# New values kept dense: one product of 256 columns per half of the rows, into two banks of PSUM

**Trace summary.** How to read it: one execution, slowest core, us unless ns; L and a number is a source line. 1 busy time by engine, 2 the same in 40 slices (tenths; PEclk the granted TensorE clock), 3 DMA queues, 4 the chain that set the end, 5 groups by cost and what they waited for, 6 DMA issues and landing times. The chain is left out here.

```text
span 2337.5 us, 50119 instructions
## 1 busy us (share of the span) xinstructions
PE 2300.5 (98%) x15564; PEld 2092.3 (90%) x15564; DVE 1822.1 (78%) x3082; ACT 1242.8 (53%) x2424; POOL 491.6 (21%) x537
## 2 busy tenths in 40 slices
PE   5999999999999999999999999999999999999999
PEld 5887777777789999999999999999999998888877
DVE  6559898988637888888888888888888876676663
ACT  3334444444336777777777777777777761111120
POOL 0002222222102222222223222222223213231100
PEclk7999999999999999999999999999999999999999
DMA  9935656556667888888888898888888887656622
GB/s 342 289 126 110 114 109 128 109 109 128 121 202 259 293 300 304 304 303 307 305 299 294 301 308 298 300 304 308 299 291 301 303 307 250 240 197 217 214 72 108
DMA packets 693166, 553.58 MB, mean 237 GB/s; under 512 B 369300, under 2 KB 608180, under 8 KB 688500
## 3 DMA queue, kind: packets, MB, share of 16 engines
q1 hardware_dynamic: 650628, 409.66, 56.4%
q0 software_dynamic: 36864, 134.23, 16.8%
q10 hardware_dynamic: 5616, 8.93, 1.1%
HBM read 449.17 MB, written 101.40 MB: 236 GB/s over the span
## 5 line engine op out<-in xcount | busy, mean ns | idle before, releaser
L1387 PE MATMUL ps<-at_pt,at_v_raw 128*128 128x128 f32 x4096 | 541.0, 275 | 1.4 <-issue 1.4
L1466 DVE CUSTOM_DVE_ANT_0 at_sm<-ps,at_mask,at_factor 128x544 f32<-128x544 f32 x512 | 400.1, 781 | 161.9 <-PE ps L1353 135.8
L1387 PEld LDWEIGHTS ps<-at_pt,at_v_raw 128*128 128x128 f32 x4096 | 497.6, 192 | 1.8 <-issue 1.6
L1526 ACT ACTIVATE at_pt<-ps 128x512 f32<-128x512 f32 x512 | 305.8, 597 | 256.1 <-PE ps L1362 248.1
L1539 ACT ACTIVATE at_pr<-at_sm,at_nm 128x544 f32<-128x544 f32 x512 | 385.2, 752 | 47.8 <-DVE at_nm L1466 46.6
L1446 DVE TENSOR_TENSOR at_k_lo<-shared,at_k_hi 128x1088 fp32r<-128x1088 f32 x256 | 327.5, 1279 | 0.0
L1362 PE MATMUL ps<-constants,at_pr 128*128 128x128 f32 x2048 | 306.2, 272 | 0.0
L1304 POOL DMA_INDIRECT at_v_raw<-v_cache,at_idx x256 | 268.1, 1047 | 113.5 <-issue 62.4
L1353 PE MATMUL ps<-at_k_hi,at_q_hi 128*128 128x256 f32 (+1 forms) x1024 | 253.5, 328 | 1.8 <-DVE at_k_lo L1446 1.0
L790 PE MATMUL ps<-xh,pr_hi 128*128 128x512 f32 x640 | 251.3, 393 | 0.0
L792 PE MATMUL ps<-xl,pr_hi 128*128 128x512 f32 x640 | 249.1, 389 | 0.0
(11 more groups left out here) (250 smaller groups left out, 3977.0 us busy)
## 6 DMA issues: line engine op xcount, KB each, us to landing
shared<-k_t SPq DMA_DIRECT2D x1024, 128.0 KB
qk_t<-pr_turned SPq DMA_DIRECT2D x320, 128.0 KB, 2.5
shared<-qk_t SPq DMA_DIRECT2D x64, 512.0 KB, 7.1
o_t<-at_ot SPq DMA_DIRECT2D x64, 512.0 KB, 5.4
o_raw<-o_t SPq DMA_DIRECT2D x32, 1024.0 KB, 5.4
shared<-ri_d SPq DMA_DIRECT2D x32, 1024.0 KB, 7.9
f_w<-wqkv SPq DMA_DIRECT2D x12, 1024.0 KB, 5.5
s_k_in<-k_cache SPq DMA_DIRECT2D x16, 512.0 KB, 7.7
```

The lines of the kernel that those rows point to most:

```text
L1387: e.matmul(sums(w, k), v_raw[:, q, c, g * D:(g + 1) * D], pt[:, jj % 4, c * P:(c + 1) * P], start=(k == 0 and c == 0), stop=False, skip_gr ...
L1466: e.tensor_tensor_reduce(out=sm[:, r, :], in0=scores(r), in1=mask[:, q, :], scale=factor[:, q, g:g + 1], scalar=3e38, op0=ALU.add, op1=ALU ...
L1526: e.activation(pt[:, jj % 4, :], ps_w(jj % 2), ACT.Copy).then_inc(s_pt, 1)
```

**Timings so far.**

- median of 3 runs: 2339.22 us (2338.94 to 2340.37)
- the profiled execution, its own time: 2339.61 us
- its span: 2337.5 us
- granted TensorE clock, mean: 0.995
- TensorE products, busy: 2300.5 us, 98%
- VectorE busy: 1822.1 us, 78%
- ScalarE busy: 1242.8 us, 53%
- GpSimd busy: 491.6 us, 21%
- products with the new values (L1394), busy: 135.2 us in 1024 records, mean 275 ns

**Reference program.**

```python
kc = k_cache[block_table].reshape(bsz, L, HK, D)      # bsz 64, L 512, HK 8, D 128
vc = v_cache[block_table].reshape(bsz, L, HK, D)
k_all = jnp.concatenate([kc, k], axis=1)              # 512 cached, 32 new
v_all = jnp.concatenate([vc, v], axis=1)
...
scores = jnp.einsum('bqhd,bkhd->bhqk', q, k_all) * SCALE
scores = jnp.where(valid[:, None, None, :], scores, -1e+30)
probs = jax.nn.softmax(scores, axis=-1)
o = jnp.einsum('bhqk,bkhd->bqhd', probs, v_all)
o = o.reshape(bsz, seqlen, HQ * D)
return jnp.einsum('bse,de->bsd', o, Wo)
```

**Modification.** The new values are stored dense, and no longer cleared by GpSimd: partitions 32r to 32r + 31 hold the value heads r and r + 4, with 128 columns each. The transposed probabilities of a group are copied twice into a tile of 256 columns, each time scaled by a column of ones and zeros, so that the first 128 columns keep the partitions of even units and the last 128 those of odd units. One product over partitions 0 to 63 with 256 columns adds the new keys' part for units 0 and 1, one over partitions 64 to 127 for units 2 and 3. The sums of a group lie in two banks (5 and 6), two units in each, for every group; ScalarE copies the two one by one. The group's transpose goes to bank 7, which alternate units' transposes use too, and the products with the new values follow the group's last product with cached values in the same step.

```diff
+C_PAIR = C_EPS + 1
+C_ALL = C_PAIR + 2
...
+    for i in range(2):
+        c[:, C_PAIR + i] = np.arange(P) // S % 2 == i
...
-            self.v_new.append(place(f"v_new{q}", [P, 2, REP * D]))
+            self.v_new.append(place(f"v_new{q}", [P, 2, D]))
+            place(f"gap_v{q}", [P, 2 * (REP - 1) * D])
...
-        pt_new = sb("pt_new", [P, 2, P])
+        pt_new = sb("pt_new", [P, 2, 2 * P])
...
-        all_turned = lambda w: ps[:, 6 - w, :]
-        turned = lambda w: ps[:, 6 - w, 0:P]
+        all_turned = ps_w(1)
+        turned = all_turned[:, 0:P]
         last_turned = ps[:, 7, 0:P]
-        sums = lambda w, k: ps[:, 5 + w, k * P:(k + 1) * P]
+        sums = lambda k: ps[:, 5 + k // 2, (k % 2) * P:(k % 2 + 1) * P]
+        half_sums = lambda h: ps[:, 5 + h, 0:2 * P]
...
-                    e.dma_start(v_new[q][r * S:(r + 1) * S, :, r * D:(r + 1) * D],
+                    e.dma_start(v_new[q][r * S:(r + 1) * S, :, :],
                                 own.rearrange("s (t g d) -> s t g d", t=2, g=QU)[:, :, r, :]).then_inc(s_vn[q], 16)
...
-                e.wait_ge(s_o, (b + 1) * 2 + 1)
+                e.wait_ge(s_o, (b + 1) * 4 + 1)
...
-                e.wait_ge(s_cleared_rs, q + 1)
+                e.wait_ge(s_proj, tiles - NT * (1 - q))
...
-            e.wait_ge(s_proj, tiles - NT)
-            e.memset(v_new[0][:, :, :], 0.0).then_inc(s_cleared_rs, 1)
-            e.wait_ge(s_proj, tiles)
-            e.memset(v_new[1][:, :, :], 0.0).then_inc(s_cleared_rs, 1)
...
                     e.wait_ge(s_e, m + 1)
                     wait(e, s_pt, m - 1)
+                    if k == 1:
+                        wait(e, s_wn, i * 4 + jj // QU)
+                        if isinstance(u, int) and u >= PER and jj == UB + 1:
+                            e.wait_ge(s_rt, 1)
                     for c in range(KC):
                         last = e.transpose(ps_w(jj % 2)[:, c * P:(c + 1) * P], pr[:, w, k, c * P:(c + 1) * P], ident)
                     last.then_inc(s_c, 1)
@@ -1365,13 +1370,13 @@
                     jj = j - 7
                     w = (jj // QU) % 2
                     n = jj // QU
-                    e.wait_ge(s_o, i * 4 + n + 1)
+                    e.wait_ge(s_pt, u - 7 + 1)
                     if isinstance(u, int) and u >= PER and jj < UB and w == 1:
                         e.wait_ge(s_ri, i * 4 + n + 2)
                         for c in range(CB - 1):
-                            e.transpose(all_turned(w)[:, (1 + c) * P:(2 + c) * P], ri_c[:, c, :], ident)
+                            e.transpose(all_turned[:, (1 + c) * P:(2 + c) * P], ri_c[:, c, :], ident)
                     e.wait_ge(s_nc, i * 4 + n + 1)
-                    e.transpose(turned(w), pr_new[:, w, :], ident).then_inc(s_cn, 1)
+                    e.transpose(turned, pr_new[:, w, :], ident).then_inc(s_cn, 1)
                 if live(8):
                     m, jj = u - 8, j - 8
                     g, q, k, w = jj % UB, (jj // UB) % 2, jj % QU, (jj // QU) % 2
@@ -1379,21 +1384,20 @@
                         e.wait_ge(s_vr[q], (i + jj // PER) * 16 * KC + 16 * KC)
                         e.wait_ge(s_vn[q], (i + jj // PER) * 16 * QU + 16 * QU)
                     if k == 0:
-                        wait(e, s_wn, i * 4 + jj // QU)
-                        if isinstance(u, int) and u >= PER and jj == UB:
-                            e.wait_ge(s_rt, 1)
+                        wait(e, s_o, i * 8 + jj // QU * 2)
+                    if k == QU // 2:
+                        e.wait_ge(s_o, i * 8 + jj // QU * 2 + 1)
                     e.wait_ge(s_pt, m + 1)
                     for c in range(KC):
-                        e.matmul(sums(w, k), v_raw[:, q, c, g * D:(g + 1) * D], pt[:, jj % 4, c * P:(c + 1) * P],
-                                 start=(k == 0 and c == 0), stop=False, skip_group_check=True)
-                if live(9) and (j - 9) % QU == QU - 1:
-                    jj = j - 9
-                    g, q, w = jj % UB, (jj // UB) % 2, (jj // QU) % 2
-                    e.wait_ge(s_wn, i * 4 + jj // QU + 1)
-                    for k in range(QU):
-                        last = e.matmul(sums(w, k), v_new[q][:, g // QU, k * D:(k + 1) * D], pt_new[:, w, :],
-                                        start=False, stop=(k == QU - 1), skip_group_check=True)
-                    last.then_inc(s_nw, 1)
+                        e.matmul(sums(k), v_raw[:, q, c, g * D:(g + 1) * D], pt[:, jj % 4, c * P:(c + 1) * P],
+                                 start=(k % 2 == 0 and c == 0), stop=False, skip_group_check=True)
+                    if k == QU - 1:
+                        e.wait_ge(s_wn, i * 4 + jj // QU + 1)
+                        for h in range(2):
+                            mine = slice(h * P // 2, (h + 1) * P // 2)
+                            last = e.matmul(half_sums(h), v_new[q][mine, g // QU, :], pt_new[mine, w, :],
+                                            start=False, stop=True, skip_group_check=True)
+                        last.then_inc(s_nw, 1)
...
-                if live(10) and (j - 10) % QU == QU - 1:
-                    jj = j - 10
+                if live(9) and (j - 9) % QU == QU - 1:
+                    jj = j - 9
                     q, t = (jj // UB) % 2, (jj // QU) % 2
                     if t == 0:
                         e.wait_ge(s_ot[q], (i + jj // PER) * 16 + 16)
                     e.wait_ge(s_nw, i * 4 + jj // QU + 1)
-                    e.activation(ot[:, q, t * QU * P:(t + 1) * QU * P], ps[:, 5 + t, :], ACT.Copy).then_inc(s_o, 1)
+                    for h in range(2):
+                        e.activation(ot[:, q, (t * 2 + h) * 2 * P:(t * 2 + h + 1) * 2 * P], half_sums(h), ACT.Copy).then_inc(s_o, 1)
                 if live(6):
                     m, jj = u - 6, j - 6
                     r, k, w = jj % 2, jj % QU, (jj // QU) % 2
@@ -1528,9 +1533,11 @@
                     jj = j - 7
                     w = (jj // QU) % 2
                     e.wait_ge(s_cn, i * 4 + jj // QU + 1)
-                    e.activation(pt_new[:, w, :], turned(w), ACT.Copy).then_inc(s_wn, 1)
+                    for h in range(2):
+                        ins = e.activation(pt_new[:, w, h * P:(h + 1) * P], turned, ACT.Copy, scale=cst[:, C_PAIR + h:C_PAIR + h + 1])
+                    ins.then_inc(s_wn, 1)
                     if isinstance(u, int) and u >= PER and jj < UB and w == 1:
-                        e.activation(rt[:, 0:CB - 1, :].rearrange("p c x -> p (c x)"), all_turned(w)[:, P:CB * P], ACT.Copy).then_inc(s_rt, 1)
+                        e.activation(rt[:, 0:CB - 1, :].rearrange("p c x -> p (c x)"), all_turned[:, P:CB * P], ACT.Copy).then_inc(s_rt, 1)
```

More of the change, by code:

```diff
@@ L64 @@
 ALIGN = 32
-C_ALL = C_EPS + 1
+C_PAIR = C_EPS + 1
+C_ALL = C_PAIR + 2
 def constants():
@@ L1209, in attention @@
         s_rows, s_factor = sem("rows"), sem("factor")
-        s_v, s_cleared_rs, s_idx, s_mask, s_qlo, s_hi, s_lo, s_s, s_max, s_e, s_ri, s_nc, s_c, s_cn, s_pt, s_wn, s_rt, s_nw, s_o = (
-            sem(n) for n in ("v", "cleared_rs", "idx", "mask", "qlo", "hi", "lo", "s", "max", "e", "ri", "nc", "c", "cn",
+        s_v, s_ri_out, s_idx, s_mask, s_qlo, s_hi, s_lo, s_s, s_max, s_e, s_ri, s_nc, s_c, s_cn, s_pt, s_wn, s_rt, s_nw, s_o = (
+            sem(n) for n in ("v", "ri_out", "idx", "mask", "qlo", "hi", "lo", "s", "max", "e", "ri", "nc", "c", "cn",
                              "pt", "wn", "rt", "nw", "o"))
@@ L1277, in store_ri @@
             def store_ri(c):
-                e.dma_start(ri_d[c:c + 1, :, :].rearrange("o n x -> (o n) x"), rt[:, c, :]).then_inc(s_cleared_rs, 16)
+                e.dma_start(ri_d[c:c + 1, :, :].rearrange("o n x -> (o n) x"), rt[:, c, :]).then_inc(s_ri_out, 16)
             def load_outputs(c):
@@ L1290, in _ @@
             e.wait_ge(s_lo, (B - 1) * (UB // 2))
-            e.wait_ge(s_cleared_rs, 2 + 16 * (CB - 1))
+            e.wait_ge(s_ri_out, 16 * (CB - 1))
             e.dma_start(ri_b[:, 0, :], ri_rows(ri_d, 0, 0)).then_inc(s_or[0], 16)
@@ L1561, in _ @@
             e.activation(rt[:, CB - 1, :], last_turned, ACT.Copy).then_inc(s_rt, 1)
-        return s_max, s_nw, s_o, s_cleared_rs, s_rt
+        return s_max, s_nw, s_o, s_ri_out, s_rt
 def by_head(x):
@@ L1587, in output_projection @@
     w_raw, o_raw, ri_b, s_w, s_o, s_on, s_ot = results
-    s_max, s_nw, s_copied, s_cleared_rs, s_rt = attended
+    s_max, s_nw, s_copied, s_ri_out, s_rt = attended
     att, inputs = late.att, late.inputs
@@ L1619, in _ @@
             e.wait_ge(s_ot[q], 16 * B // 2 + 16)
-        e.wait_ge(s_cleared_rs, 2 + 16 * CB)
+        e.wait_ge(s_ri_out, 16 * CB)
         load_o(0, 3, 3, 1)
@@ L1637, in _ @@
         e.wait_ge(s_nw, 2 * B)
-        e.wait_ge(s_copied, 2 * B + 1)
+        e.wait_ge(s_copied, 4 * B + 1)
         inputs.clear(e)
```

**Forecast.** TensorE's stream was taken to bound the attention stage. Overlap saves 0.2 us a group, 26 us, less 5 us for passages, leaving 21 us: 2318 us, range 2284 to 2343, chances 0.67 faster, 0.18 the same, 0.15 slower.

**Outcome.**

| | before | after |
|---|---|---|
| median | 2339.34 us (8 runs) | 2330.06 us (8 runs, 2328.73 to 2330.97) |
| span of the profiled execution | 2337.5 us | 2327.6 us |
| TensorE products, busy | 2300.5 us | 2290.2 us |
| TensorE weight loads, busy | 2092.3 us | 2024.6 us |
| ScalarE busy | 1242.8 us | 1282.3 us |

What follows compares the result with a forecast made beforehand.

Steps and rivals of the forecast that it cites:

- TensorE bounds the attention: Attention stage, 850 to 1950 us: TensorE is busy for all but 1 us, so only what shortens its stream counts.
- halves of the rows overlap: Products with the new values: each takes 64 of 128 rows, so two on different halves overlap, two at a time.
- three places of 0.2 us instead of four: Each group's products with the new values take 0.61 us instead of 0.81, saving 0.2 us a group, 26 us in all.
- the term for the passages: Going from whole rows to halves and back may expose product latency: 0.04 us a group, 5 us, taken off the saving.
- would alone save nothing: New-value products: fewer rows and weight loads alone gain 0 us, as columns are as many and records follow at their pace.
- The danger that was named: Sums lose their second buffer; the first half's copy should still be out before the next group's product, about 1.3 us behind.
- The strongest way to a slower kernel: Halves do not overlap, and the exponential ahead of ScalarE's copy makes TensorE wait 0.2 us a group, 26 us: 2365 us.
- lower bound, full overlap: Products with the new values overlap fully, saving 0.4 us a group: 2284 us, the fast end of the range.

**Why the gain was less than half of what was forecast.**

The kernel became 9.3 us faster, where 21 us had been forecast. The main cause: in each of the 128 groups, running the two half-row products side by side saves two places of 0.216 us (a place is the time that one record takes alone), 0.43 us, and the two passages between whole and half rows that this needs take 0.39 us back. Hardly a tenth of the overlap's worth is left, and about as much again comes from the records being fewer and longer.

| us | a group | 128 groups |
|---|---|---|
| four records of 256 columns for eight of 128 | -0.03 | -4 |
| two places saved by the overlap | -0.43 | -55 |
| two passages between whole and half rows | +0.39 | +50 |
| sum | -0.07 | -9 |
| group of the trace, start to start | -0.062 | -7.9 |
| measured, whole kernel | | -9.3 |

The same three terms come out of four traces, each kernel differing from the one ahead of it by one step. A group takes 9.333 us before, 9.301 us with both products of 256 columns over all 128 rows, 9.693 us with both on rows 0 to 63, and 9.271 us with each on its own half: -0.032, +0.392 and -0.422 us. The kernels took 2338.8, 2334.2, 2385.3 and 2330.1 us. The first step also holds the rest of the change.

That TensorE bounds the attention and that the change acts on the time only through its stream was right: it is busy for 1099.5 of 1100 us after as before. ScalarE's extra 36 us of work did not show.

The forecast that halves of the rows overlap was right. It had been read from short products of the prologue whose records of 32 columns followed each other 27 ns apart at a granted clock of 0.50, an estimated 13 ns at the full one, where a quarter of a record of 128 columns over whole rows is 28 ns. With both products put on the same half the kernel took 2385.3 us, with one left out 2332.2 us, about the changed kernel's 2330.1 us. The Trainium skill, TensorEngine Tiling (Array Packing), Tiling Modes, says that different tiles can execute their loads and products in parallel; the trace agrees, the two halves' records start 7 ns apart.

The step "three places of 0.2 us instead of four" was wrong. It let the first record of one product and the last record of the other stand alone, with an overlap only in between. The trace has two places with one record of each half in both, so the overlap saves 0.43 us a group (55 us), not 0.2 us (26 us).

The step that failed most was the term for the passages, "0.04 us a group, 5 us", taken off without a row to size it by. It measures 0.39 us a group, 50 us. One passage is about 0.195 us. Into the half rows it is 0.093 us in which nothing new starts (records start 0.205 us apart across it, 0.112 us without it), and 0.104 us more from the first place to the second (0.320 us, 0.216 us between later ones). The second part is read as a weight load in the open, since the trace shows the first load starting at the same instant as its product, where between whole-row products it runs 0.11 us ahead; that reading was not tested by itself. Back to whole rows it comes to the same: from the last record with new values to the second record of the scores it is 0.528 us with both products on one half, and 0.334 us with whole rows. With the two products kept apart, so that there are four passages in a group, the kernel took 2433.4 us; 0.43 us of lost overlap and 0.39 us for two passages, added to the changed kernel, give 2435. The Trainium skill, TensorEngine Tiling (Array Packing), Tiling Modes, says: "Changing tiling mode (not just tile) drains the TensorE". The trace agrees with the 0.093 us. Going from one half to the other cost nothing: with the two products issued twice in turn, a group took 0.429 us more, two places of 0.216 us.

The statement that fewer weight loads and rows "would alone save nothing" was off by half of what was gained. With both products over all 128 rows, no overlap and no passage, the kernel took 2334.2 us beside 2338.8, 4.6 us less. The statement took a record of 128 columns to cost about 0.10 us, a distance of 0.81 us over eight records; but the product behind them starts 0.03 us after the last one, which makes that distance too short. By the records' starts one of 128 columns costs 0.112 us, and one of 256 costs 0.216 us, so the wider ones save 0.03 us a group. Of the 4.6 us, the group's start-to-start distance shows 4.1; how the rest of the change, the clearing and the banks, shares in what remains was not tried.

The danger that was named, that the sums' single buffer would make TensorE wait, did not come true: both copies ended 0.43 us before the next group's first product in the group looked at, and in no group of the trace did TensorE wait for them. The strongest way to a slower kernel had been named as halves that do not overlap and a TensorE that waits 0.2 us a group for ScalarE's scaled copies of the probabilities; neither shows in the trace after. The forecast's lower bound, full overlap, had a sum of its own that does not fit: 0.4 us a group is 51 us and 2288 us; the 2284 us given go with 0.43 us.

The overlap gave 29 us more than forecast and the passages took 45 us more, so the two errors stand against each other, with 4 us for the records: 21 + 29 - 45 + 4 is 9. That the time still lay inside the range, while neither size was right, is luck.

**What to carry to other kernels.**

Half-row products on different halves ran at the price of one here, but only within a stretch of them: with a passage at 0.195 us either way, a stretch must save more than 0.39 us, so gather such products rather than slip a single pair in between whole-row ones. By the prices measured here, two groups' worth behind one pair of passages would save about 0.86 us and pay 0.39 us; that is an estimate, and was not tried. Where records are short, count their starts, since fewer and longer ones of the same columns were already cheaper (0.216 us for 256 columns, 0.224 us for twice 128). To find a passage, look in the weight loads for a load that starts together with its product; what it costs is read from the starts of the records around it.

**What the runs showed of the hardware.**

Not expected: the four records of two float32 products on different halves start in two pairs, each of one record from either product, while a lone product's two records start 0.32 us apart (0.216 us away from a passage). Whether the records are queued alternately or pass each other was not tried.

Not expected either: across a passage no weights are loaded ahead, in either direction (load and product start together at 1403.74 and at 1404.37), while between whole-row products the load runs 0.11 us ahead, and in the second place of the half rows 0.21 us. A second round of two half-row products added exactly its two places, 0.43 us in a group.
